# A vision transformer with attention and experts in one kernel: order of the first loads, place of the experts' weight loads, fewer copies for the last group, last two tiles scattered from SBUF

### What does this kernel compute?

```python
h = patches @ W.T + b + pos                       # 2304 tokens x 256
h = layernorm(h + attn_a(h))                      # 16 heads, a window of 64 about the diagonal
x = h + attn_b(rmsnorm(h) * ln1)                  # rotary, 8 key heads, causal
r = rmsnorm(x) * ln2
w = top2(softmax(r @ router))                     # 2 of 8 experts, weights normalised
moe = sum_e w[e] * (silu(r @ gate[e]) * (r @ up[e])) @ down[e]     # 256 -> 896 -> 256
out = layernorm(h + (x + moe))
```

### What was edited?

The first copies are reordered: `tok_w` goes out on ScalarE's queue, the constants that step 0 needs come before the second patches, and SyncE waits for them before it issues eight large late weights. All small late constants go out on ScalarE's queue. The splits of `tok_w` and of the first layer's `wv` move from step 1 to step 0; folding ln1 into weights moves behind the first addition of step 1. The loads of the first two experts' weights were eight pieces in steps 20 to 24; they are two whole loads in step 24, behind that step's expansion. The last group's values are spread for one image instead of three. The tile before last is, like the last, scattered from SBUF with no store and fetch ahead of it. One addition for each batch of the last stage is folded into another operation.

```diff
+        late_weights = [(wo[0], a_wo), (wqk[1], b_wqk), (wv[1], b_wv), (cosT, rope_cos), (sinT, rope_sin),
+                        (rotm, rotate), (wo[1], b_wo), (ln2w[0:ROWS], ln2)]
...
+        def images(step, lag):
+            return LAST_ROWS // SEQ if step == GROUPS - 1 + lag else IPG
...
         def attention_sp(sp):
             sp.dma_start(pat[0], ...).then_inc(pat_loaded[0], 16)
-            sp.dma_start(tokw, tok_w).then_inc(tokw_loaded, 16)
-            sp.dma_start(pat[1], ...).then_inc(pat_loaded[1], 16)
             for dst, src in consts[0::2]:
                 sp.dma_start(dst, src).then_inc(consts_loaded, 16)
-            for dst, src in late_consts[0::2]:
+            sp.wait_ge(consts_loaded, 16 * len(consts))
+            sp.dma_start(pat[1], ...).then_inc(pat_loaded[1], 16)
+            for dst, src in late_weights:
                 sp.dma_start(dst, src).then_inc(late_loaded, 16)
...
-                    for b in range(IPG):
+                    for b in range(images):
                         sp.dma_start(vrep[l][SEQ * h:SEQ * (h + 1), b], ...)
...
                 if live(step, 3):
                     expand_v(1, s - 2)
+                if step == GROUPS + 2:
...
+                    for e in range(RAW):
+                        pool.dma_start(raw[e][:], expert_w[:, e]).then_inc(expert_loaded[e], 16)
                 if live(step, 0):
                     low_x(0, s + 1)
+                if step == 0:
+                    pool.wait_ge(tokw_loaded, 16)
+                    low_weights(0, 2)
...
-                for e, piece in WEIGHT_PIECES.get(step, ()):
-                    col = slice(piece * PIECE, (piece + 1) * PIECE)
-                    pool.dma_start(raw[e][:, col], expert_w[:, e, col]).then_inc(expert_loaded[e], 16)
...
         def attention_act(act):
+            act.dma_start(tokw, tok_w).then_inc(tokw_loaded, 16)
...
-                    for w, w_parts in to_split:
-                        A.activation(w_parts[0][:], w, ACT.Copy).then_inc(pat_high, 1)
+                for w, w_parts in {0: to_split[:2], 1: to_split[2:]}.get(step, ()):
+                    A.activation(w_parts[0][:], w, ACT.Copy).then_inc(pat_high, 1)
...
-                    if at == TILES - 1:
+                    if at is not None and at >= TILES - 2:
                         pool.wait_ge(dw_loaded[par], 8 * j + 16 - 8 * par)
                         P.tensor_copy(cidx[i][:], dw[:, row_of(j, at), 0]).then_inc(idx_ready, 1)
                         return
...
-                    if at == TILES - 1:
-                        pool.wait_ge(y_copied, TILES)
+                    if at is not None and at >= TILES - 2:
+                        pool.wait_ge(y_copied, at + 1)
                         src = yb[at % 2][:]
...
-                    V.tensor_scalar(ve[:, b], mvs[:, b, :, 1:2], LN_EPS, None, ALU.add).then_inc(refined, 1)
...
-                    V.tensor_tensor(t, y, y, ALU.mult).then_inc(refined, 1)
+                    V.scalar_tensor_tensor(u, mvs[:, b, :, 1:2], LN_EPS, y, ALU.add, ALU.mult).then_inc(refined, 1)
                     dve.wait_ge(refined, n + 1)
-                    V.tensor_tensor(t, t, v, ALU.mult).then_inc(refined, 1)
+                    V.tensor_tensor(t, u, y, ALU.mult).then_inc(refined, 1)
```

More of the change, by code:

```diff
@@ L57 @@
 LOOP_END = GROUPS - 2
[L58 to L63, removed]
 def program(nc, patches, tok_w, tok_b, pos, a_wqk, a_wv, a_wo, b_wqk, b_wv, b_wo, ln1, ln2, router,
@@ L257, in program @@
                   (eio[:], expert_iota), (base_row[:], base_rows)]
-        late_consts = [(wo[0], a_wo), (win[0:ROWS], window), (wqk[1], b_wqk), (wv[1], b_wv), (ln1c[:], ln1),
-                       (cosT, rope_cos), (sinT, rope_sin), (hm4b, headmask4b), (rotm, rotate), (wo[1], b_wo), (cau[0:ROWS], causal),
-                       (ln2w[0:ROWS], ln2), (routw, router), (rb[:], region_base),
+        late_weights = [(wo[0], a_wo), (wqk[1], b_wqk), (wv[1], b_wv), (cosT, rope_cos), (sinT, rope_sin), (rotm, rotate),
+                        (wo[1], b_wo), (ln2w[0:ROWS], ln2)]
+        late_consts = [(win[0:ROWS], window), (ln1c[:], ln1), (hm4b, headmask4b), (cau[0:ROWS], causal),
+                       (routw, router), (rb[:], region_base),
                        (thr[:], thresholds), (tid[:], tile_ids), (bef[:], before), (cstep[:], col_step),
@@ L268, in steps @@
                 if s == 1:
-                    eng.wait_ge(late_loaded, 16 * len(late_consts))
+                    eng.wait_ge(late_loaded, 16 * len(late_weights + late_consts))
                 body(s, s % 2, s)
@@ L279, in split_count, with spreads @@
             return g - EMBED_FIRST + 1 + len(to_split)
+        def images(step, lag):
+            return LAST_ROWS // SEQ if step == GROUPS - 1 + lag else IPG
+        def spreads(n):
+            return 144 * n if not isinstance(n, int) or n < GROUPS else 144 * (GROUPS - 1) + 48 * (LAST_ROWS // SEQ)
         def live(step, lag):
@@ L289, in attention_sp, with spread_v @@
             sp.dma_start(pat[0], patches[:, 0:1].rearrange("p o (t r) -> p (o t) r", r=ROWS)).then_inc(pat_loaded[0], 16)
-            sp.dma_start(tokw, tok_w).then_inc(tokw_loaded, 16)
-            sp.dma_start(pat[1], patches[:, 1:2].rearrange("p o (t r) -> p (o t) r", r=ROWS)).then_inc(pat_loaded[1], 16)
             for dst, src in consts[0::2]:
                 sp.dma_start(dst, src).then_inc(consts_loaded, 16)
-            for dst, src in late_consts[0::2]:
+            sp.wait_ge(consts_loaded, 16 * len(consts))
+            sp.dma_start(pat[1], patches[:, 1:2].rearrange("p o (t r) -> p (o t) r", r=ROWS)).then_inc(pat_loaded[1], 16)
+            for dst, src in late_weights:
                 sp.dma_start(dst, src).then_inc(late_loaded, 16)
-            def spread_v(l):
+            def spread_v(l, images):
                 for h in range(3):
-                    for b in range(IPG):
+                    for b in range(images):
                         sp.dma_start(vrep[l][SEQ * h:SEQ * (h + 1), b],
@@ L315, in body @@
                         sp.wait_ge(AB[0]["vx"], s)
-                    spread_v(0)
+                    spread_v(0, images(step, 0))
                 if live(step, 2):
@@ L321, in body @@
                         sp.wait_ge(AB[1]["vx"], before_it)
-                    spread_v(1)
+                    spread_v(1, images(step, 2))
                 if live(step, 4):
@@ L346, in expand_v @@
             def expand_v(l, n):
-                pool.wait_ge(AB[l]["vrep"], 144 * n)
+                pool.wait_ge(AB[l]["vrep"], spreads(n))
                 if past(n - 1):
@@ L355, in expand_v, with low_weights @@
                                 ALU.mult).then_inc(AB[l]["vx"], 1)
+            def low_weights(first, end):
+                for i in range(first, end):
+                    w, w_parts = to_split[i]
+                    pool.wait_ge(pat_high, i + 1)
+                    P.tensor_tensor(w_parts[1][:], w, w_parts[0][:], ALU.subtract).then_inc(pat_low, 1)
             def low_x(l, n):
@@ L373, in body @@
                     expand_v(1, s - 2)
+                if step == GROUPS + 2:
+                    pool.wait_ge(AB[0]["v"], 3)
+                    pool.wait_ge(AB[1]["v"], 1)
+                    pool.wait_ge(AB[0]["y"], 2)
+                    pool.wait_ge(pat_low, len(to_split))
+                    for e in range(RAW):
+                        pool.dma_start(raw[e][:], expert_w[:, e]).then_inc(expert_loaded[e], 16)
                 if live(step, 0):
                     low_x(0, s + 1)
+                if step == 0:
+                    pool.wait_ge(tokw_loaded, 16)
+                    low_weights(0, 2)
                 if live(step, 3):
@@ L405, in body @@
                 if step == 1:
[L406 to L409, removed]
+                    low_weights(2, len(to_split))
                 if step is None or EMBED_FIRST <= step + 2 < GROUPS:
@@ L430, in attention_act @@
         def attention_act(act):
+            act.dma_start(tokw, tok_w).then_inc(tokw_loaded, 16)
             for dst, src in consts[1::2]:
                 act.dma_start(dst, src).then_inc(consts_loaded, 16)
-            for dst, src in late_consts[1::2]:
+            for dst, src in late_consts:
                 act.dma_start(dst, src).then_inc(late_loaded, 16)
@@ L558, in body @@
                     copy_ot(0, Lb[0], s)
+                if step == 0:
+                    act.wait_ge(tokw_loaded, 16)
                 if step == 1:
                     act.wait_ge(ln_folded, 2 * KT)
-                    for w, w_parts in to_split:
-                        A.activation(w_parts[0][:], w, ACT.Copy).then_inc(pat_high, 1)
+                for w, w_parts in {0: to_split[:2], 1: to_split[2:]}.get(step, ()):
+                    A.activation(w_parts[0][:], w, ACT.Copy).then_inc(pat_high, 1)
                 if step is None or EMBED_FIRST <= step + 2 < GROUPS:
@@ L650, in body @@
                 nR = s - 3
```

(28 more changed lines are left out.)

### What does the profiler show before the change?

One profiled execution on the slowest core, in us unless ns is written; L12 is line 12 of the kernel. 1 busy time (PEld: TensorE's weight loads), 2 busy tenths in 40 slices (PEclk: granted clock), 3 DMA queues, 4 the chain that ended last, 5 costly groups with the idle time before them and its releaser, 6 DMA issues.

```text
span 911.0 us, 20636 instructions
## 1 busy us (share of the span) xinstructions
PE 830.6 (91%) x6131; PEld 753.8 (83%) x6132; DVE 523.2 (57%) x1435; ACT 349.9 (38%) x942; POOL 533.5 (59%) x510
## 2 busy tenths in 40 slices
PE   5779999999999999999763599999999999999986
PEld 4668998999989999998653499999999999999952
DVE  1456667777677776775654554545545554545527
ACT  1434565656656566654444211111121111112115
POOL 2354565666665766655565698644647377784151
PEclk8889999999999999999895699999999999999998
DMA  6111222222222222212253634314140134443137
GB/s 206 44 46 52 57 76 66 67 66 78 66 72 65 67 78 61 76 51 84 71 175 103 200 145 156 145 39 150 35 153 26 35 126 156 138 152 93 58 92 248
DMA packets 61654, 88.23 MB, mean 97 GB/s; under 512 B 19477, under 2 KB 49482, under 8 KB 60852
## 3 DMA queue, kind: packets, MB, share of 16 engines
q1 hardware_dynamic: 47904, 41.26, 16.1%
q0 software_dynamic: 11216, 45.02, 14.6%
q10 hardware_dynamic: 2500, 1.52, 0.6%
HBM read 51.27 MB, written 22.80 MB: 81 GB/s over the span
## 4 chain that ended last, share of the span: by engine, by line
PE 79%; SPq 5%; issue 5%; DMA 4%; DVE 3%; POOL 3%; ACT 1%; ACTq 0%; POOLq 0%; DVEq 0%
PE L L788 7%; PE X L1294 5%; PE Y L813 4%; PE X L1295 4%; PE X L1296 4%; SPq L300 4%; PE L L1296 4%; PE L L1295 4%; PE L L1294 4%; PE X L813 4%; PE L L1318 4%; PE L L765 4%; PE Y L1295 3%; PE Y L1294 3%; PE Y L1296 3%
## 5 line engine op out<-in xcount | busy, mean ns | idle before, releaser
L1224 DVE CAST act_high<-L 128x512 fp32r<-128x512 f32 x86 | 53.7, 624 | 167.0 <-PE L L1318 167.0
L1069 POOL TENSOR_TENSOR w_high<-raw,nil 128x5376 fp32r<-128x5376 f32 x7 | 64.0, 9148 | 76.3 <-PE L L1296 76.3
L363 POOL TENSOR_TENSOR ot_low<-work,ot_high 128x216 fp32r<-128x216 f32 x44 | 24.9, 566 | 126.5 <-ACT ot_high L493 126.5
L1294 PE MATMUL L<-w_high,act_high 128*128 x301 | 92.0, 306 | 0.0
L352 POOL TENSOR_TENSOR work<-work 108x768 f32<-108x768 f32 x44 | 69.2, 1574 | 37.5 <-DMA work<-work 36.3
L1296 PE MATMUL L<-w_high,act_low 128*128 x301 | 85.4, 284 | 0.0
L788 PE MATMUL L<-work 128*128 128x108 f32 x616 | 81.1, 285 | 4.4 <-ACT xt_high L463 3.0
L1295 PE MATMUL L<-w_low,act_high 128*128 x301 | 85.0, 283 | 0.0
L1071 POOL TENSOR_TENSOR w_low<-raw,w_high 128x5376 fp32r<-128x5376 f32 x7 | 82.8, 11824 | 0.5
L788 PEld LDWEIGHTS L<-work 128*128 128x128 f32 x616 | 75.5, 199 | 8.6 <-ACT xt_high L463 6.2
L1145 ACT ACTIVATE sg<-Y 128x384 f32<-128x384 f32 x43 | 21.1, 491 | 148.4 <-PE Y L1296 148.4
(11 more groups left out here) (229 smaller groups left out, 2396.4 us busy)
## 6 DMA issues: line engine op xcount, KB each, us to landing
raw<-in_expert_w POOLq DMA_DIRECT2D x6, 2688.0 KB, 9.1
work<-work SPq DMA_DIRECT2D x396, 36.0 KB
work<-in_patches SPq DMA_DIRECT2D x22, 324.0 KB, 3.1
xa<-expert_rows_in SPq DMA_DIRECT2D x43, 128.0 KB, 2.1
raw<-in_expert_w POOLq DMA_DIRECT2D x8, 672.0 KB, 5.9
yt<-expert_rows_out POOLq DMA_DIRECT2D x42, 128.0 KB, 2.4
raw<-token_rows_out POOLq DMA_DIRECT2D x18, 256.0 KB, 4.6
expert_rows_out<-rr SPq DMA_DIRECT2D x22, 128.0 KB, 1.7
```

Source lines behind the costliest of these rows:

```text
L1069: P.tensor_tensor(h, raw[e % RAW][:], nil[:].to_broadcast([128, EXPERT_COLS]), ALU.add).then_inc(high_part, 1)
L1224: V.tensor_copy(high, src).then_inc(high_done, 1)
L1294: T.matmul(ps, x[0], w_high, start=start, stop=False)
```

### How fast was the old version?

| what | value |
|---|---|
| time, median of 3 runs | 911.93 us (909.96 to 912.16) |
| profiled execution: its own time, span | 912.74 us, 911.0 us |
| mean granted TensorE clock | 0.956 |
| PE, PEld busy | 91%, 83% |
| DVE, ACT, POOL busy | 57%, 38%, 59% |
| granted clock 0 to 20, 440 to 460, 480 to 500, 880 to 895 us | 0.88, 0.83, 0.50, 0.89 |
| one expert's weights, issue to landing (2,688 KB) | 9.1 us |
| last stage: VectorE's period for one batch on the chain | 1.94 us |

### What was predicted before the run?

TensorE was taken to bound most of the kernel (91% busy), with gains in three stretches where it waits: 4.5 + 3.5 + 4.3 = 12.3 us, giving 899.6 us, range 893.5 to 906.

### Faster or slower?

New time over old: 0.9771, so faster.

| | before | after |
|---|---|---|
| median | 912.04 us (909.96 to 913.83, 4 runs) | 891.43 us (889.71 to 891.91, 4 runs) |
| ratio, 95% interval | 1 | 0.9771 [0.9747, 0.9796] |
| profiled execution: own time, span | 912.74, 911.0 us | 891.91, 889.7 us |
| mean granted TensorE clock | 0.956 | 0.966 |

The change gives 20.6 us, where 12.3 were forecast. Landmarks that both traces have show where the 21.3 us of the two spans lie: the first residual sum of layer b on VectorE (`rr<-L,hc`), GpSimd's masking of layer a's values in step 20 (`work<-work 108x768`), the first tile's split (`xhigh`), the copy of the last tile's result (`rr<-L,dw`), and the end.

What follows compares the result with a forecast made beforehand.

Steps and rivals of the forecast that it cites:

- The drain: Attention pipeline's end: six fewer spread issues before each of two GpSimd expansions, less a scatter delayed by weight loads; net 3.5 us.
- the last group's shorter spreads: Before two GpSimd expansions: spreads fall from nine to three, six issues of 0.72 us go; counted 3 and 2 us.
- The loss behind the two loads: GpSimd's queue: both experts' weights, 9.1 us each, precede a scatter the next step's normalisation needs; about 1.5 us lost.
- The start: Kernel's beginning: constants landing about 2 us earlier and some 2.5 us from splits done a step earlier; together 4.5 us.
- the earlier constants: First loads: with only the needed bytes in front, constants landing at 12.9 us come about 2 us earlier.
- The share of the splits: Early steps: GpSimd's run 4.7 us shorter frees a held VectorE operation; less TensorE's 2 us projection, some 2.5 us gained.
- The tail: Kernel's end: 2.8 us from the dropped fetch, 1.5 us from faster matmul records and removed additions; together 4.3 us.
- The fetch left out: Tile before last: without its fetch only the last tile's copy, about 874.8 us, holds the last scatter; 2.8 us gained.

### Why was the prediction right in direction and too small in size?

The change gives 20.6 us (912.0 to 891.4) where 12.3 were forecast. The main cause of the outcome, the largest of several, is that the experts' weights no longer move in steps 20 to 23, while the attention pipeline drains. With only their loading in eight pieces in steps 20 to 24 put back, the kernel took 898.8 instead of 891.4 us: 7.4 of the 20.6 us. Most of that is their traffic: with the eight issues in place but 4 KB each it took 893.3 us, and GpSimd's wait for spread copies in step 21 was 1.15 us as in the changed kernel, where 672 KB pieces made it 3.5. The last copy of that step landed 4.39 us after its issue beside a piece of 672 KB and 2.02 us beside one of 4 KB. The Trainium skill, "DMA: Bandwidth & Descriptors", section "Queues, rings and completion order", says that a DMA engine takes turns between the queues that have work, a whole packet at a time. The late landing of the small copies, which SyncE issued while GpSimd's piece moved, fits this; the turns themselves no run here shows.

- *The drain, forecast 3.5 us, gave 9.8.* This is the step that failed. I counted only the last group's shorter spreads (3 and 2 us) and a loss of 1.5 us from both loads now ahead of a scatter, and nothing for the traffic that the move takes out of steps 20 to 23. The idle time of 3.6 to 3.8 us before two of GpSimd's expansions was read as the price of nine issues; part of it was a copy slowed by the pieces. With nine copies and no pieces the two waits were 1.65 and 1.41 us, with nine copies and the pieces 4.44 and 3.99 us. An expansion with 3.35 us of such a wait, in step 21, lay on the chain that ended last and was not in the sum at all. The shorter spreads were themselves too dear in the sum: with nine copies put back the kernel took 895.1 us, 3.7 over. With both put back it took 901.2 us, and the time from step 20 to the first expert tile was as long as before (99.7 and 99.9 us, against 90.1 in the changed kernel).
- *The loss behind the two loads, forecast 1.5 us, was not there, but is close.* In the changed kernel the last normalisation does not wait for the scatter issued behind them. With the eight small pieces added, its input was there 3 us earlier, and it waited 2.37 us for a scatter that took 15.66 us to land. With nine spread copies put back the loads went out later, and it waited 2.19 us for one that took 15.44 us; that is more than half of what the nine copies cost. The mechanism was right, and the margin is about nil: by an estimate from these two landings the scatter lands in the changed kernel at 477.2 us, and the operation that needs it starts at 476.95. In the run where the input came earlier the wait took the gain away again.
- *The start, forecast 4.5 us, gave 8.1.* Of these, 3.7 us lie ahead of the third group's embedding sum and 4.4 between it and layer b's first sum. The 2 us of the earlier constants were right (11.81 against 13.80 us at the first embedding sum). The share of the splits of weights into high and low parts was mis-sized: 2.5 us were counted. With all splits put back into step 1 the kernel took 897.3 us, 5.9 over, and the stretch from the third embedding sum to layer b's first sum grew by 5.0 us. A VectorE operation was held for 5.70 us, until GpSimd's last split ended. I had taken off a projection of 2 us that TensorE does meanwhile, and left out that TensorE then stands idle and goes on at 1.2 GHz: twelve projection records took 2.49 instead of 1.34 us. The Trainium skill, "SBUF — State Buffer", section "SBUF: two separate sides", says that VectorE and GpSimd share a pair of ports, that certain VectorE operations need it, and that who loses it is blocked for the other's whole instruction. The trace agrees in part: the 5.70 us are longer than any one split (3.45 us at most) and end with the last split.
- *The tail, forecast 4.3 us, gave 3.3.* The fetch left out gives 2.2 us at the last scatter and not 2.8, since the last tile's copy starts at 875.5 in the kernel before where I took it to end at 874.8, and the last scatter was issued at 879.1 and not at 877.8. Of this 0.9 us is lost again, as the last scatter took 3.03 instead of 2.12 us to land. TensorE's last addition ends 2.2 us sooner after that copy (26.0 instead of 28.2 us): its first rows come 1.5 us sooner, the first eight records take 4.0 instead of 5.3 us, at a granted clock of 1.00 where it was 0.83, and a wait for rows costs 0.54 us. VectorE's period fell from 1.94 to 1.74 us for a batch, so TensorE and no longer VectorE sets the pace, and 1.0 us comes out behind the last addition.

Three parts taken back one by one, the drain's two together, and the tail as read from the traces sum to more than the whole: 5.9 for the splits, 4.1 for the order of the first loads, 9.8 for the drain and 3.3 for the tail, 23.1 against 20.6 us. The excess lies within the intervals of the single runs. Inside the start it is the other way: at layer b's first sum the trace with the splits put back is 3.5 us behind the changed kernel's, and the one with the order put back 1.2 us, together 4.7 of the 8.1 us. In four runs that leave the start as it is this sum came 0.6 to 1.3 us earlier than in the changed kernel's own trace, so one trace is not enough to share out the rest, and no run takes both back. How much of the loads' order is real beyond 2.1 us stays open. The tail has no run of its own.

### What carries over to other kernels?

Before pricing a wait for a small copy by its own issues, look at what large transfer is in flight at that time: moving the large one can be worth more than shortening the small ones. A wait of TensorE in a stretch that otherwise runs at full clock can cost its own length and slower matmuls behind it, so price it by the distance between two landmarks, not by the idle time. And a bulk load put ahead of a scatter in one queue sets a floor under whatever waits for that scatter.

### What did the runs show of the hardware?

- Eight transfers of 672 KB from DRAM, 5.5 to 6.0 us each to land (medians of three kernels), raised the wait for 36 KB copies by 2.2 to 2.4 us in a step in which one of them was in flight. The last copy took 4.39 instead of 2.02 us.
- Two loads of 2,688 KB issued back to back with little else moving ran at 416 GB/s over 10 us at a DMA share of 1.00 (busy times by stretch, after):

```profile
462.00:472.00 10.00, 6.05 (x28) 5.62 (x28) 3.67 (x16) 3.38 (x11) 3.14 (x4) 0.50 1.00 416
```

- A scatter of 108 rows that GpSimd issued 3.9 us behind the first of these loads took 15.4 to 15.7 us to land in two runs; the median of such scatters around it was 2.7 us in the changed kernel.
- A VectorE operation on 108x2 elements was held for 4.5 and 5.7 us, over four and five back-to-back GpSimd instructions and not one, until the last of the splits ended. The operations of 0.15 to 0.17 us just ahead of it, one input or output of which lies in PSUM, passed beside the same run, and so did two of 0.15 us on 108x1 elements with nothing in PSUM, at 43.8 us in the kernel before.
